# Eight-sequence delta-rule attention stage: a reordered join, and sequence 0's triangular substitution on VectorE

**Profiler page.** The page is one execution under the profiler, slowest core; times in us unless marked ns, Lnnn a source line. Parts: engine busy times, 40 slices in busy tenths (PEclk is TensorE's granted clock), DMA queues, the critical chain, the costliest instruction groups (busy, mean ns, idle before and its releaser), DMA issues. The chain is left out here.

```text
span 1920.2 us, 22830 instructions
## 1 busy us (share of the span) xinstructions
PE 1669.5 (87%) x8588; PEld 1118.6 (58%) x8588; DVE 982.6 (51%) x2206; ACT 544.6 (28%) x1180; POOL 760.9 (40%) x948
## 2 busy tenths in 40 slices
PE   4358899898989898879429999999999999999997
PEld 2235566656565656565316667766676556666664
DVE  3538798989888897875461011111013333344422
ACT  3242534334262615232121111111102322222220
POOL 1655657575858576550222334323323111011100
PEclk9669889999989898979659999999999999999999
DMA  3010111111111010101141333323322000000000
GB/s 108 17 23 17 23 28 45 28 45 29 45 28 32 14 50 12 50 12 34 53 158 30 80 86 88 68 37 83 80 37 38 1 22 23 22 23 23 11 7 16
DMA packets 108318, 77.99 MB, mean 41 GB/s; under 512 B 57384, under 2 KB 101424, under 8 KB 108208
## 3 DMA queue, kind: packets, MB, share of 16 engines
q1 hardware_dynamic: 95920, 59.74, 11.0%
q0 software_dynamic: 12288, 16.79, 5.1%
HBM read 51.34 MB, written 25.17 MB: 40 GB/s over the span
## 5 line engine op out<-in xcount | busy, mean ns | idle before, releaser
L383 DVE SCALAR_TENSOR_TENSOR a_firT<-a_v_ch,a_fir_lw,a_firT 128x511 f32<-128x511 f32 (+14 forms) x480 | 342.8, 778 | 0.0
L1521 DVE TENSOR_SCALAR ex_ye<-ps,gT 128x256 f32<-128x256 f32 x64 | 30.9, 484 | 390.1 <-PE ps L1886 390.1
L1886 PE MATMUL ps<-ex_w,ex_mid 128*128 128x256 f32 x1024 | 224.0, 379 | 0.0
L1873 PE MATMUL ps<-ex_gx,ex_w 128*128 128x512 f32 x512 | 222.7, 595 | 0.0
L1886 PEld LDWEIGHTS ps<-ex_w,ex_mid 128*128 128x128 f32 x1024 | 193.9, 190 | 29.8 <-issue 4.3
L1706 POOL DMA_INDIRECT acc_dram<-ex_ye,idxT x64 | 100.2, 1566 | 279.1 <-DVE ex_ye L1521 279.0
L1769 ACT ACTIVATE ex_mid<-ps 128x512 f32<-128x512 f32 x128 | 76.4, 597 | 382.1 <-PE ps L1873 382.1
L1873 PEld LDWEIGHTS ps<-ex_gx,ex_w 128*128 128x128 f32 x512 | 97.6, 191 | 118.8 <-issue 118.4
L693 POOL TENSOR_TENSOR a_prod<-a_Yp,a_spare 128x126 f32<-128x126 f32 (+22 forms) x248 | 153.4, 619 | 25.5 <-DMA a_Yp<-y_dram 5.8
L1087 PE MATMUL ps<-a_firT,a_w_f 128*128 128x512 f32 x256 | 128.7, 626 | 18.8 <-DVE a_firT L383 18.8
L695 POOL TENSOR_TENSOR a_spare<-a_spare,a_prod 128x126 f32<-128x126 f32 (+22 forms) x248 | 132.3, 533 | 19.4
(11 more groups left out here) (275 smaller groups left out, 2947.3 us busy)
## 6 DMA issues: line engine op xcount, KB each, us to landing
ex_w<-in_L_ffn_w SPq DMA_DIRECT2D x16, 1024.0 KB, 8.7
a_xa<-in_L_attn_hidden_states SPq DMA_DIRECT2D x8, 512.0 KB, 4.1
a_xr<-in_L_attn_hidden_states SPq DMA_DIRECT2D x8, 512.0 KB, 4.6
a_Yp<-y_dram SPq DMA_DIRECT2D x16, 256.0 KB, 3.8
acc_dram<-a_xr SPq DMA_DIRECT2D x8, 512.0 KB, 4.4
xn_dram<-a_gxn SPq DMA_DIRECT2D x8, 512.0 KB, 3.1
l_xw<-acc_dram SPq DMA_DIRECT2D x8, 512.0 KB, 3.9
out<-l_xw SPq DMA_DIRECT2D x8, 512.0 KB, 2.9
```

The costliest lines, as they stand in the source:

```text
L383: nc.vector.scalar_tensor_tensor(out[:, kind, c, s:], v, w[:, c, n - 1 - s:n - s], out[:, kind, c, s:], ALU.mult, ALU.add).then_inc(fir_st ...
L1873: ins = mm(ps[:, up_bank(e, half, f), :], w1[j][:, c, f * P:(f + 1) * P], gx[j][:, c, half * 512:(half + 1) * 512], start=c == 0, stop=c = ...
L1886: ins = mm(dn_slot(n), mid[half][:, f, (n % 4) * CAP:(n % 4 + 1) * CAP], w2[j][:, f, :], start=f == 0, stop=f == FB - 1)
```

**Old kernel.**

- time, median of 3 runs: 1917.98 us (1912.71 to 1931.97)
- the profiled execution's own time: 1921.95 us
- its span in the profile: 1920.2 us
- PE busy: 1669.5 us (87%)
- DVE busy: 982.6 us (51%)
- POOL busy: 760.9 us (40%)
- ACT busy: 544.6 us (28%)
- PE / DVE / POOL busy in the stretch 480 to 581 us, about one round: 92.16 / 89.11 / 67.86 us of 101
- mean granted TensorE clock in that stretch: 0.92

**Task.**

```python
# layer 0 attention, 8 sequences of 512 tokens, 4 heads of 64, chunks of 32
q, k, v = silu(causal_dwconv(x @ W_q)), silu(causal_dwconv(x @ W_k)), silu(causal_dwconv(x @ W_v))
q, k = l2norm(q), l2norm(k); v, kb = v * beta, k * beta
att = where(tri, 0, -(kb @ k.T))                 # per head and chunk of 32
for i in range(1, chunk):                        # the substitution, row after row
    att[i, :i] += att[i] @ att
att = att + eye
u, w = att @ v, att @ kb
for each chunk i:                                # the scan
    u_adj = u_i - w_i @ S
    o_i = q_i @ S + where(strict, 0, q_i @ k_i.T) @ u_adj
    S = S + k_i.T @ u_adj
fir_s, fir_l = causal_dwconv(v, 3 taps), causal_dwconv(v, 31 taps)
hid = gelu([x, fir_s, fir_l, delta_out] @ W_fuse1); p = gates(hid @ W_fuse2)
o = rmsnorm(mix of fir_s, fir_l, delta_out, v by p) @ W_o
# then a mixture of 8 experts, a linear attention layer and a gated feed-forward layer
```

**Modification.** In join, VectorE takes the row sums of the k and q squares before the convolution of block 5 and before sequence e's norm, and `scales(b)` comes after 3 FIR taps of that place instead of 11; the 25 taps are split 4, 3, 8, 10 instead of 4, 5, 6, 4, 6. ScalarE scales the Y blocks of the first half before it copies u and w out, and those of the second half two places earlier. TensorE forms the second half's Gram matrices directly behind `u_w(d, 1)`. On GpSimd the two power operations of routing and of the next norm move from ahead of the substitution to behind its steps 8 and 10. The substitution of sequence 0 alone moves from GpSimd to VectorE, ahead of sequence 0's first 20 FIR taps.

```diff
--- before.py
+++ after.py
@@ -538,6 +538,22 @@
                 nc.vector.tensor_tensor(by_head(d_tok[:, t, :]), by_head(bank(1, 0, D)),
                                         spread(rs[d % 2][:, t, H:2 * H], 2, DK), ALU.mult).then_inc(d_ready, 1)
 
+            def solve_first():
+
+
+                nc.vector.memset(spare[:, 0:512], 0.0).then_inc(solved, 1)
+                dve.wait_ge(solved, 1)
+                for half in range(2):
+                    nc.vector.memset(spare[64 * half:64 * half + 64, half:512:34], 1.0).then_inc(solved, 1)
+                dve.wait_ge(Yp_in, 32)
+                for k in range(31):
+                    c, r = k // 2 + 1, 31 - k
+                    m = prod[:, 0:c * r].rearrange("p (c i) -> p c i", c=c)
+                    dve.wait_ge(solved, 3 + 2 * k)
+                    nc.vector.tensor_tensor(m, spread(Yp[:, k + 1:32, k], 1, c), spread(Tp[:, 0:c, k], 2, r), ALU.mult).then_inc(solved, 1)
+                    dve.wait_ge(solved, 4 + 2 * k)
+                    nc.vector.tensor_tensor(Tp[:, 0:c, k + 1:32], Tp[:, 0:c, k + 1:32], m, ALU.add).then_inc(solved, 1)
+
             def join(b, d, e, r):
                 k = [FIR_EARLY]
 
@@ -574,24 +590,23 @@
                     mix_sum(e, 2)
                     mix_sum(e, 3)
                 if b is not None:
+                    kq_sums(b, 0)
                     conv(b, 5)
-                    kq_sums(b, 0)
+                    kq_sums(b, 1)
                 if e is not None:
                     o_norm(e, 0)
                     o_sums(e, 1)
-                if b is not None:
-                    kq_sums(b, 1)
-                rest_of(5)
+                rest_of(3)
+                if b is not None:
+                    scales(b)
                 if e is not None:
                     o_norm(e, 1)
-                rest_of(6)
-                if b is not None:
-                    scales(b)
+                if b is not None:
                     masked_loc(b, 0)
-                rest_of(4)
+                rest_of(8)
                 if e is not None:
                     add_out(e, 0)
-                rest_of(6)
+                rest_of(10)
                 if e is not None:
                     add_out(e, 1)
                     route_stats(e)
@@ -632,6 +647,8 @@
                     norm_rows(nxt)
                 if d is not None:
                     scan(d, 3)
+                if b == 0:
+                    solve_first()
                 more(FIR_EARLY)
                 if e is not None:
                     route_scores(e)
@@ -675,7 +692,11 @@
                 pool.tensor_tensor(rs[b % 2][:, 2 * p:2 * p + 2, :], ss[:, 16 * p:16 * p + 16].rearrange("p (t h) -> p t h", t=2),
                                    mhalf[:, 0:16].rearrange("p (t h) -> p t h", t=2), ALU.pow).then_inc(rs_ready, 1)
 
-            def solve(b):
+            def route_pow(e):
+                pool.wait_ge(g_mean_ready, e * MERGE + MERGE)
+                pool.tensor_tensor(g_rstd[:], g_var[:, 0, :], mhalf[:, 0:NT], ALU.pow).then_inc(g_rstd_ready, 1)
+
+            def solve(b, e):
 
 
                 n = b * NSOLVE
@@ -687,6 +708,10 @@
                     pool.memset(spare[64 * half:64 * half + 64, half:512:34], 1.0).then_inc(solved, 1)
                 pool.wait_ge(Yp_in, b * 32 + 32)
                 for k in range(31):
+                    if k == 8 and e is not None:
+                        route_pow(e)
+                    if k == 10 and b + 1 < B:
+                        norm_pow(b + 1)
                     c, r = k // 2 + 1, 31 - k
                     m = prod[:, 0:c * r].rearrange("p (c i) -> p c i", c=c)
                     pool.wait_ge(solved, n + 3 + 2 * k)
@@ -717,21 +742,21 @@
                     mixb_of(e, 3)
                 if b is not None:
                     conv(b, 4)
-                if e is not None:
-                    o_pow(e, 1)
                 if b is not None:
                     kq_pow(b, 0)
                     kq_pow(b, 1)
                 if e is not None:
-                    pool.wait_ge(g_mean_ready, e * MERGE + MERGE)
-                    pool.tensor_tensor(g_rstd[:], g_var[:, 0, :], mhalf[:, 0:NT], ALU.pow).then_inc(g_rstd_ready, 1)
-                if b is not None and b + 1 < B:
-                    norm_pow(b + 1)
+                    o_pow(e, 1)
 
             def main(b, d, e, nxt):
-                if b is not None:
-                    solve(b)
+                if b:
+                    solve(b, e)
+                elif b == 0:
+                    norm_pow(1)
+                if b is not None:
                     vk_of(b)
+                elif e is not None:
+                    route_pow(e)
 
             norm_pow(0)
             stages(join, main)
@@ -877,6 +902,9 @@
                 if b is not None:
                     v_out(b, 0, e)
                     v_out(b, 1, e)
+                if b is not None:
+                    scaled_Y(b, 0)
+                    scaled_Y(b, 1)
                 if d is not None:
                     uw_out(d, 0)
                     uw_out(d, 1)
@@ -884,17 +912,14 @@
                     oT_out(e, 0)
                     oT_out(e, 1)
                 if b is not None:
-                    scaled_Y(b, 0)
-                    scaled_Y(b, 1)
+                    scaled_Y(b, 2)
+                    scaled_Y(b, 3)
                 if d is not None:
                     wT_out(d, 0)
                     wT_out(d, 1)
                 if e is not None:
                     oT_out(e, 2)
                     oT_out(e, 3)
-                if b is not None:
-                    scaled_Y(b, 2)
-                    scaled_Y(b, 3)
                 if d is not None:
                     uw_out(d, 2)
                     uw_out(d, 3)
@@ -1198,6 +1223,8 @@
                 if d is not None:
                     u_w(d, 0)
                     u_w(d, 1)
+                if b is not None:
+                    gram(b, 1, 2)
                 if e is not None:
                     out_T(e, 0, b)
                     out_T(e, 1, b)
@@ -1208,15 +1235,13 @@
                     out_mm(e, 0)
                     out_mm(e, 1)
                 if b is not None:
-                    gram(b, 1, 2)
+                    gram(b, 1, 4)
                 if d is not None:
                     u_w(d, 2)
                     u_w(d, 3)
                 if e is not None:
                     out_T(e, 2, b)
                     out_T(e, 3, b)
-                if b is not None:
-                    gram(b, 1, 4)
                 if e is not None:
                     out_mm(e, 2)
                     out_mm(e, 3)
```

**Forecast.** The prediction took TensorE as the fullest engine, VectorE close behind, so only ending TensorE waits counts. Start 19 plus steady rounds 13 gave 32 us; 1918 - 32 = 1886 us, 1870 to 1902 in 8 cases of 10.

**After the run.** Change in run time: -1.3%.

The changed kernel takes 1893.7 us (median of 4 runs, 1888.8 to 1897.28), the kernel before 1915.58 us beside it; the ratio is 0.987 with a 95% interval of 0.9843 to 0.9897. Measured again, beside the kernel before, it took 1897.22 us against 1922.1 us, ratio 0.9871 (0.9839 to 0.9902). So the medians lie 22 and 25 us apart, and both ratios stand for 25 us, 1.3%.

What follows compares the result with a forecast made beforehand.

Steps and rivals of the forecast that it cites:

- the start of the stage: Start of the attention stage: TensorE's 37.1 us wait for sequence 0's solved blocks shortens; gain about 19 us.
- waits for solved blocks in the later rounds: Steady rounds: seven other TensorE waits, 16.8 us in sum, nearly all removed; 13 us taken, with shorter waits for scaled Y.
- The 62 dependent operations on VectorE: Sequence 0's substitution on VectorE: 0.28 us each with the gap, 17 us for 62.
- the 94.5 us of the forecast: Start of the stage: sequence 0's solved blocks back at about 94.5, some 20 us earlier.
- free at about 104 us: Start of the stage: VectorE free after 13 us of taps and 4.5 of convolutions, slightly late; 1.5 us taken off.
- removed waits come through in the steady rounds: Steady rounds: removed waits for solved blocks mostly shorten the time, not all; 13 us with shorter waits for scaled Y.
- the substitution would end about 6 us earlier in each round: Steady rounds: earlier scales and Y, and GpSimd freed of routing statistics, end the substitution about 6 us earlier.
- seven alike waits: TensorE's other seven waits for solved blocks, after the start, counted together as 16.8 us.
- The way to the other side: Seven rounds: TensorE's queue waits for scaled Y, ScalarE's u and w copies behind, 4 to 5 us each; about 1930 us.

**Why the prediction was right in the start and mis-placed the rest.**

The forecast was 1918 - 32 = 1886 us, with a range of 1870 to 1902 us: 19 us from the start of the stage and 13 us from waits for solved blocks in the later rounds. Measured were 1893.7 us, inside the range.

**The cause of the gain is the start of the stage.** Before, TensorE stood still for 37.1 us while GpSimd solved sequence 0 and VectorE had nothing to do. With that substitution alone moved to VectorE, the kernel ran at 0.9907 of before (0.9876 to 0.9938), 18 us of the 25, and the wait fell to 18.9 us. The forecast for this term was 19 us: it is the step that was right, in mechanism and in size. Its parts came out as follows, and two of them erred in opposite directions.

- The 62 dependent operations on VectorE were put at 17 us, from one narrow and one wide operation; they took 19.9 us. The step from one to the next was 0.32 us rather than 0.28. That the blocks came back at 95.3 us, near the 94.5 us of the forecast, is in part luck: the chain was 2.9 us longer than estimated, but it also began 1.9 us earlier than in the kernel before, since its input had landed at 67.9 instead of 69.9 us, which the forecast did not foresee. The Trainium skill, "GPSIMD Engine Reference", Key points, says that VectorE is about twice as fast for elementwise work. The trace has 37.9 us on GpSimd against 19.9, but 9.8 of the 37.9 are one product of 31 elements beside VectorE's taps; without it the ratio is 1.4, which is less than the page states.
- VectorE was expected to be free at about 104 us behind the pushed taps and convolutions, 1.5 us late. It was free at 104.3 us, and by the distance before (7.9 us behind the solved blocks) it was wanted at 103.2.
- The round with this wait was 18.0 us shorter in the first pair of profiles, 14.7 in the second profile of the changed kernel, and 18.5 in that of the kernel with the substitution alone moved.

**The step that failed is that removed waits come through in the steady rounds (13 us).** The forecast took the waits for solved blocks there, and said that the substitution would end about 6 us earlier in each round, which would remove them, and that most would come through. It ended about 10 us earlier (91 to 94 us behind a middle round's first transpose instead of 103 to 108), and the waits were removed (6.7 us in five middle rounds to none), but nothing that can be told from scatter came through: the five rounds took 518.0 us before (521.1 with the start alone changed), and 517.0 and 517.5 in two profiles of the changed kernel. The order and the power operations alone measured 12 us, close to the 13, but that nearness is luck: what of it could be placed lies in the last round. What stands in the middle rounds in the waits' place is VectorE's pace. From a round's first transpose to the end of VectorE's residual add passed 53.9 to 54.3 us in three of the five rounds before (56.4 and 59.4 in the others) and 53.7 to 54.3 us in all five after, although TensorE had one wait less; it now waits for that add instead, 13.3 us in the five rounds. From there to the next round's first transpose passed 48.3 us in four of the five rounds before, and 49.1 to 50.6 after. VectorE's taps take 245.4 us instead of 231.9 in these rounds: GpSimd's substitution and its wide products now run beside more of them.

**VectorE and TensorE set the middle rounds together.** With GpSimd's substitution made one element wide, which also leaves sequences 1 to 7 without their inverses, the taps fell by 6.8 us a round and the round by 3.7, and the whole by 26 us by the ratios. So slower taps do lengthen the round, by about half of what they lose. With six taps moved behind the place at which TensorE waited, that wait fell from 15.7 to 2.9 us, another grew to 26.4, and the time stayed (1898.4 against 1897.2 us); in its one profile the middle rounds were 1.0 us longer each and the last round 4.8 us shorter. Putting the two power operations ahead of the substitution again gave the taps their speed back (46.1 us a round), yet the kernel took 1904.4 us: the wait for solved blocks returned with 4.4 us in the five middle rounds and 3.5 in the last, which was 3 to 5 us longer. Its ratio, 0.9901 (0.9873 to 0.9929), is not clear of the changed kernel's 0.9871 (0.9839 to 0.9902). I had expected 1886 us of that run, so the tap speed alone is not the limit. That TensorE is the other limit is argued from its share of busy time (92% in the run with the narrow substitution) and from waits that change their place; no run took work off TensorE alone.

**The new order does pay, at the end of the stage.** In the last round (the ninth of ten) no new sequence is projected, and TensorE waited 7.4 us for the last solved blocks. That wait is gone, and the round fell from 89.3 us (87.2 with the start alone changed) to 80.8 us (82.3 in the second profile). The order and the moved power operations alone measured 0.9939 (0.9912 to 0.9966), 12 us; in its profile the last round is 5 to 7 us shorter and the five middle rounds aren't. The forecast hadn't named the last round: it counted its 7.4 us among seven alike waits.

**The total:** 32 us were forecast, 22 and 25 measured. The way to the other side that was named, TensorE held by scaled Y with 4 to 5 us more in each round, had a true beginning only: that wait went from 7.5 to 10.4 and 13.0 us in five rounds, in two profiles. Why single rounds of one kernel differ by 2 to 5 us from the next was not tested. The granted clock alone doesn't order them: before, the rounds of 107.8, 102.7 and 102.2 us had a mean of 0.89, 0.93 and 0.92.

**What to carry to other kernels.**

In a software pipeline, cost the first and last rounds by themselves: here 18 us off a wait of 37 us at the fill (the start of the pipeline) and a wait of 7 us at the drain (its end) were nearly the whole gain that could be placed, and an engine that idles in the fill can do there what it has no room for later. In the full rounds of this kernel, with VectorE 90% busy, a wait that was removed came back elsewhere, and only faster taps on VectorE shortened them; so look for a second engine as full as that before you count a wait as a gain. Before starting a GpSimd chain earlier, look at which VectorE instructions it will then run beside, and count their slower speed.

**What the runs showed of the hardware.**

VectorE's taps, which have two SBUF inputs, and GpSimd's products slow each other. Ten taps and the products beside them in the changed kernel, first VectorE, then GpSimd (its eight products take the same 1.05 to 1.08 us):

```profile
481.45 9.52 DVE L383 SCALAR_TENSOR_TENSOR a_firT<-a_v_ch,a_fir_lw,a_firT 128x510 f32<-128x510 f32 x10
```

```profile
481.58 1.08 POOL L729 TENSOR_TENSOR a_vk<-a_k_tok,a_ns 128x256 f32<-128x256 f32 x1
```

The same before, where narrow steps of the substitution ran beside the taps, and the products beside VectorE's small operations:

```profile
505.37 7.72 DVE L383 SCALAR_TENSOR_TENSOR a_firT<-a_v_ch,a_fir_lw,a_firT 128x510 f32<-128x510 f32 x10
```

```profile
514.86 0.61 POOL L704 TENSOR_TENSOR a_vk<-a_k_tok,a_ns 128x256 f32<-128x256 f32 x1
```

And with the substitution one element wide, when it and the products were over:

```profile
471.23 6.66 DVE L383 SCALAR_TENSOR_TENSOR a_firT<-a_v_ch,a_fir_lw,a_firT 128x510 f32<-128x510 f32 x10
```

A tap is 0.67 us alone, 0.77 beside narrow products and 0.95 beside wide ones, and a wide product goes from 0.61 to 1.05 us. At the start of the stage, one product of 31 elements on GpSimd lasted 9.79 us while VectorE's taps beside it kept 0.67 us, and it ended 0.1 us behind the last tap (kernel before). The Trainium skill, "SBUF — State Buffer", section "SBUF: two separate sides", says that the port pair of these two engines is an exclusive lock, held for the whole instruction, also for a VectorE operation with two SBUF inputs against a GpSimd operation that reads SBUF, and that whichever starts first gets it. The trace agrees in that the two delay each other; who has to wait, and that one product was held through the whole row of taps, differs from place to place, and no run here tells why. Over the middle rounds it cost VectorE 13.5 us of tap time (2.7 us a round) when the overlap moved.

TensorE's granted clock was on average 0.78 and 0.81 of full speed in two profiles of the round with the 37 us wait, and 0.82 to 0.84 in three profiles with 19 us of it, against 0.91 to 0.94 in the middle rounds. The lower of the clock's two levels is half of full speed, so I estimate from these means and the rounds' lengths 51 to 59 us at it with the long wait and 37 to 44 us with the short one.
